# A graph network on one core: x's copies earlier in a slot, one leaky step a slot later, the fifth group in the first stage, and both turned heads of a pair copied by ScalarE

### Which function is being tuned?

```python
# first part: 8 heads
xp = x @ W_proj                                   # xh: its 8 slices of 32 columns
scores = leaky_relu(a_src[:, :, :, None] + a_dst[:, :, None, :] + b_att, 0.2)
att = softmax(where(A > 0, scores, -1e30))        # per head, 128 x 128
x = layernorm(x + relu(att @ xh))
x_in = x
# second part, l = 0, 1, 2
scores = leaky_relu(si[:, :, None] + sj[:, None, :] + attn_b[l], 0.2)
agg = softmax(where(A or identity, scores, -inf)) @ x
h = layernorm(x + agg) * g1[l] + beta1[l]
ff = gelu(h @ W1[l] + b1[l]) @ W2[l] + b2[l]
x = layernorm(h + ff) * g2[l] + beta2[l]
# end
out = layernorm(x_in + x)
```

### What was edited?

x of group 4 is loaded earlier (behind the second layer's W2), turned in slot -2 and projected in the first half of slot -1, with the banks of the groups before it. In the first slots ScalarE copies the odd turned heads too (`headT`), which VectorE copied; the attention's leaky step comes behind the two head leaky steps in slots with q = 1, and the exponential likewise at q = 2; VectorE takes `max_and_shift` ahead of `normalize("n1")`. In the later slots ScalarE's copies of x (`xT_part`, `xh_part`) stand ahead of the gelu of the same step, and the leaky step of the head scored at step 6 moves from step 7 to step 1 of the next slot, behind that step's gelu.

```diff
--- before.py
+++ after.py
@@ -188,10 +188,10 @@
 
 
         def x_bank(k, part):
-            return ([Z, V1] if k < TEAM else [V0, V1] if k == TEAM else [Z, T])[part]
+            return ([Z, V1] if k <= TEAM else [Z, T])[part]
 
         def project_bank(k, g):
-            return up_bank[g % 2] if k < TEAM else HB
+            return up_bank[g % 2] if k <= TEAM else HB
 
         agg_bank = [Z, Z, T, T]
 
@@ -222,7 +222,6 @@
         s_edge1 = sem("self_edges_ready")
         s_hb = sem("heads_bank_filled")
         s_hb_free = sem("heads_bank_read")
-        s_hb_odd = sem("odd_heads_bank_read")
         s_proj = sem("projected")
         s_src = sem("xh_and_src_ready")
         s_xb = sem("x_bank_filled")
@@ -300,10 +299,7 @@
 
         def hT_read(n):
 
-
-            if n < TEAM * H:
-                return (s_hb_odd, n // 2 + 1) if n % 2 else (s_hb_free, n // 2 + 1)
-            return s_hb_free, n + 1 - TEAM * H // 2
+            return s_hb_free, n + 1
 
         def turn_bank(n):
             return V0 if n < TEAM * H and n % 2 else HB
@@ -413,8 +409,9 @@
                         load_w1(b)
                 if j >= FIRST + 2:
                     load_w2(j - FIRST - 2)
+                if j == FIRST + 2:
+                    load_x(TEAM)
                 if heads_of(j + 1, 0) is not None:
-                    load_x(heads_of(j + 1, 0))
                     load_adj(heads_of(j + 1, 0))
                 if heads_of(j, 0) is not None:
                     head_terms_out(heads_of(j, 0))
@@ -676,31 +673,27 @@
                     head_exp(k, q, 2 * q)
                     head_exp(k, q, 2 * q + 1)
                     headT(k, 2 * q)
-                    if q < 2 and xk < TEAM:
+                    if q < 2:
                         xh_part(xk, 2 * q)
+                    headT(k, 2 * q + 1)
+                    if q < 2:
                         xh_part(xk, 2 * q + 1)
-                    if q == 3 and xk + 1 < TEAM:
+                    if q == 3 and xk < TEAM:
                         xT_part(xk + 1, 0)
                         xT_part(xk + 1, 1)
-                    if q == 1 and later:
-                        leaky(*later)
-                    if q == 2:
-                        if after:
-                            for part in range(KD):
-                                nT_part(*after, part)
-                        if later:
-                            exponential(*later)
+                    if q == 2 and after:
+                        for part in range(KD):
+                            nT_part(*after, part)
                     if q + 1 < PAIRS:
                         head_leaky(k, 2 * q + 2)
                         head_leaky(k, 2 * q + 3)
                     elif k + 1 < TEAM:
                         head_leaky(k + 1, 0)
                         head_leaky(k + 1, 1)
-                if xk == TEAM:
-                    for part in range(2):
-                        xT_part(xk, part)
-                    for g in range(G):
-                        xh_part(xk, g)
+                    if q == 1 and later:
+                        leaky(*later)
+                    if q == 2 and later:
+                        exponential(*later)
                 if after:
                     act.wait_ge(s_bias, 1)
                     gelu_part(*after, 0)
@@ -716,22 +709,24 @@
                 for f in range(FT):
                     if done and f < len(done[2]):
                         headT(done[0], done[2][f])
+                    if xk is not None and f == 3:
+                        xT_part(xk, 0)
+                        xT_part(xk, 1)
+                    if xk is not None and f in (4, 5):
+                        xh_part(xk, f - 4)
                     if now and f < 5:
                         gelu_part(*now, f + 3)
                     if after and f == 5:
                         gelu_part(*after, 0)
-                    if f in (2, 3, 6) and scored(j, f) and f < 5:
+                    if f == 1 and scored(j - 1, 6):
+                        head_leaky(*scored(j - 1, 6))
+                    if f in (2, 3) and scored(j, f):
                         head_leaky(*scored(j, f))
                     if f == 3 and later:
                         leaky(*later)
                     if f == 4 and after:
                         for part in range(KD):
                             nT_part(*after, part)
-                    if xk is not None and f == 3:
-                        xT_part(xk, 0)
-                        xT_part(xk, 1)
-                    if xk is not None and f in (4, 5):
-                        xh_part(xk, f - 4)
                     if f == 5:
                         if later:
                             exponential(*later)
@@ -751,8 +746,6 @@
                             gelu_part(*after, 1)
                         if later:
                             probsT(*later)
-                        if scored(j, 6):
-                            head_leaky(*scored(j, 6))
                         if after:
                             gelu_part(*after, 2)
 
@@ -798,15 +791,13 @@
             def project(k, g, turned=0):
 
                 pe.wait_ge(s_xb_free, KD * k + g // 2 + 1)
-                if k < TEAM:
+                if k <= TEAM:
 
                     wait(pe, s_src, k * G + max(g - 1, 0))
                 else:
                     pe.wait_ge(s_src, k * G + g)
                     if g == 0:
                         pe.wait_ge(*hT_read(turned - 1))
-                        if turned == TEAM * H:
-                            pe.wait_ge(*hT_read(turned - 2))
                 c = slice(g * P, (g + 1) * P)
                 for d in range(KD):
                     mm = pe.matmul(project_bank(k, g)[:, 0:PW], xT[:, d, c], wp[:, d, :],
@@ -915,25 +906,21 @@
                         if q == 2:
                             turn_norm(*after)
                         if q == 3:
+                            pe.wait_ge(s_src, (TEAM + 1) * G)
                             up(*after, 0)
                             up(*after, 1)
-                    if xk < TEAM and q < 2:
+                    if q < 2:
                         project(xk, 2 * q)
-                    if xk + 1 < TEAM and q == 3:
+                    if xk < TEAM and q == 3:
                         turn_x(xk + 1, 0)
                         turn_x(xk + 1, 1)
                     turn_head(k, 2 * q + 1, 0)
                     head_sum(k, q, EARLY[q], 0)
-                    if xk < TEAM and q < 2:
+                    if q < 2:
                         project(xk, 2 * q + 1)
                     for b, f in pieces[4 * q:4 * q + 4]:
                         weights_bias(b, f)
                     head_sum(k, q, EARLY[q], 1)
-                if xk == TEAM:
-                    for part in range(2):
-                        turn_x(xk, part)
-                    for g in range(G):
-                        project(xk, g, TEAM * H)
                 if later:
                     if after:
                         pe.wait_ge(s_nT_lo, rank[after] * KD + KD)
@@ -1088,11 +1075,6 @@
                 dve.scalar_tensor_tensor(top0[:, k % 2, hs, :], finite0[:, hs, :], SLOPE, finite0[:, hs, :],
                                          ALU.mult, ALU.min).then_inc(s_htop, 1)
 
-            def headT(k, h):
-                n = k * H + h
-                dve.wait_ge(s_hb, n + 1)
-                dve.tensor_copy(turned(n), turn_bank(n)[:, :]).then_inc(s_hb_odd, 1)
-
             def take_heads(k, b, heads):
                 n = len(heads) * G
                 dve.wait_ge(s_hsum, k * H + heads[-1] + 1)
@@ -1224,8 +1206,7 @@
                     pair(xk, 1)
                     return
                 for q in range(PAIRS):
-                    headT(k, 2 * q + 1)
-                    if q == 1 and xk < TEAM:
+                    if q == 1:
                         head_terms_ready(xk)
                     if q + 2 < PAIRS:
                         pair(k, q + 2)
@@ -1238,10 +1219,10 @@
                     if q == 0 and after:
                         attention_sums(*after)
                     if q == 1:
+                        if later:
+                            max_and_shift(*later)
                         if after:
                             normalize("n1", rank[after], xs[:, after[0] % RS, :, :])
-                        if later:
-                            max_and_shift(*later)
                         if lk is not None:
                             heads_stats(lk)
                     if q == 2:
@@ -1261,8 +1242,6 @@
                             for g in range(G):
                                 src_dst(*latest, g)
                             turn_dst(*latest)
-                if xk == TEAM:
-                    head_terms_ready(xk)
 
             def slot(j):
                 before, now, after, later, latest = (unit(j + i) for i in range(-1, 4))
```

### What did one profiled run look like?

How to read it: one execution, slowest core, us unless ns; L and a number is a source line. 1 busy time by engine, 2 the same in 40 slices (tenths; PEclk the granted TensorE clock), 3 DMA queues, 4 the chain that set the end, 5 groups by cost and what they waited for, 6 DMA issues and landing times.

```text
span 1854.0 us, 27607 instructions
## 1 busy us (share of the span) xinstructions
PE 1679.3 (91%) x8353; PEld 1429.4 (77%) x8353; DVE 1303.8 (70%) x4974; ACT 1034.3 (56%) x2494; POOL 844.7 (46%) x1001
## 2 busy tenths in 40 slices
PE   4866899989999999999999999999999899999995
PEld 3755778878787887878777778777878788888884
DVE  2467477757678786765858887585767878666676
ACT  4676465665566556656655665575566563444431
POOL 1321254554464444444545434463454553644563
PEclk8576899999999999999999999999999999999998
DMA  5323111102011110101101121110101000000001
GB/s 196 98 96 99 41 41 41 35 7 73 9 41 52 35 52 29 49 33 41 41 26 38 41 69 35 41 41 21 55 7 47 29 30 23 12 7 12 12 2 45
DMA packets 60980, 78.85 MB, mean 43 GB/s; under 512 B 8712, under 2 KB 36640, under 8 KB 60832
## 3 DMA queue, kind: packets, MB, share of 16 engines
q1 hardware_dynamic: 60288, 76.54, 13.1%
q10 hardware_dynamic: 416, 0.52, 0.1%
q0 software_dynamic: 128, 0.02, 0.0%
HBM read 68.31 MB, written 8.75 MB: 42 GB/s over the span
## 4 chain that ended last, share of the span: by engine, by line
PE 60%; ACT 22%; DVE 11%; issue 5%; POOL 1%; DMA 1%; ACTq 0%; SPq 0%; POOLq 0%; DVEq 0%
PE bank L892 22%; ACT w L620 7%; PE bank L768 7%; PE bank L770 7%; PE bank L769 7%; PE bank L837 5%; PE bank L856 4%; ACT w L610 4%; PE bank L812 3%; PE bank L825 3%; DVE w L1054 2%; ACT L643 2%; ACT w L643 2%; DVE xs L1123 2%; PE bank L865 2%
## 5 line engine op out<-in xcount | busy, mean ns | idle before, releaser
L892 PE MATMUL bank<-w,gelu 128*128 128x256 f32 x3072 | 730.0, 381 | 1.4 <-DVE xs L1193 1.2
L892 PEld LDWEIGHTS bank<-w,gelu 128*128 128x128 f32 x3072 | 571.8, 190 | 80.1 <-DVE xs L1193 2.2
L660 ACT ACTIVATE gelu<-bank,bias 128x512 f32<-128x512 f32 x384 | 263.5, 687 | 636.4 <-PE bank L770 634.4
L768 PE MATMUL bank<-nT_hi,w_hi 128*128 128x512 f32 x768 | 375.4, 489 | 28.4 <-ACT gelu L660 20.5
L770 PE MATMUL bank<-nT_hi,w_lo 128*128 128x512 f32 x768 | 306.6, 399 | 0.0
L769 PE MATMUL bank<-nT_lo,w_hi 128*128 128x512 f32 x768 | 306.5, 399 | 0.0
L483 POOL TENSOR_TENSOR rstd_n<-vareps_n,half_neg 128x4 f32<-128x4 f32 x96 | 108.1, 1126 | 342.4 <-DVE vareps_n L1117 342.4
L1043 DVE TENSOR_TENSOR nT_lo<-bank,nT_hi 128x512 fp32r<-128x512 f32 x96 | 62.0, 686 | 262.4 <-ACT nT_hi L654 262.4
L507 POOL TENSOR_TENSOR xs<-xs,gamma 128x256 f32<-128x256 f32 x192 | 151.9, 791 | 199.8 <-PE bank L865 199.8
L1054 DVE CUSTOM_DVE_ANT_0 w<-w,edge 128x128 f32<-128x128 f32 x704 | 211.9, 356 | 17.1 <-DMA w<-head_terms 16.5
L620 ACT ACTIVATE w<-w,top,edged 128x128 f32<-128x128 f32 x512 | 203.2, 481 | 0.0
(11 more groups left out here) (106 smaller groups left out, 2358.1 us busy)
## 6 DMA issues: line engine op xcount, KB each, us to landing
w<-head_terms SPq DMA_DIRECT2D x128, 256.0 KB, 3.8
w<-unit_terms SPq DMA_DIRECT2D x48, 256.0 KB, 3.2
xin<-in_x_dram SPq DMA_DIRECT2D x16, 512.0 KB, 5.8
out_dram<-xs SPq DMA_DIRECT2D x16, 512.0 KB, 3.2
adj_in<-in_adj_dram SPq DMA_DIRECT2D x16, 256.0 KB, 5.9
w<-in_L_gnn_W_dram SPq DMA_DIRECT2D x3, 1024.0 KB, 7.5
unit_terms<-endsT SPq DMA_DIRECT2D x192, 0.5 KB
xs<-in_L_gnn_W_dram SPq DMA_DIRECT2D x4, 512.0 KB, 7.3
```

The costliest lines, as they stand in the source:

```text
L660: act.activation(gelu[:, e % RG, :], up_bank[f % 2][:, :], ACT.Gelu, bias=bias1[:, l * FT + f:l * FT + f + 1]).then_inc(s_g, 1)
L768: pe.matmul(dst, a_hi, b_hi, start=first, stop=False)
L892: mm = pe.matmul(half(down_bank[g], g), gelu[:, e % RG, c], w2[:, l, f, :], start=f == 0 and g % 2 == 0, stop=f == FT - 1 and g % 2 == 1)
```

### What were the times without the change?

| what | value |
|---|---|
| time, median of 3 runs | 1853.58 us |
| the profiled execution's own time | 1855.85 us |
| its span | 1854.0 us |
| TensorE matmul busy | 1679.3 us (91%) |
| VectorE busy | 1303.8 us (70%) |
| ScalarE busy | 1034.3 us (56%) |
| GpSimd busy | 844.7 us (46%) |
| TensorE busy from 50 to 200 us | 108.8 us of 150 |
| TensorE busy from 300 to 1500 us | 1125.4 us of 1200 |

### What happened to the run time?

New time over old: 0.9667, so faster.

| | before | after |
|---|---|---|
| time, median | 1854.4 us (4 runs, 1851.58 to 1855.8) | 1792.11 us (4 runs, 1792.04 to 1793.32) |
| ratio to before, 95% interval | | 0.9667 (0.9651 to 0.9684) |
| span of the profiled execution | 1854.0 us | 1790.3 us |
| first copy of turned probabilities behind the first stage | 205.5 us | 202.4 us |
| from there to the last such copy | 1578.2 us | 1517.5 us |

The kernel became 62.3 us faster. The last two rows of the table are starts of ScalarE's copy of the turned probabilities, of which there is one in each slot: they part the gain of the two traces into 3.1 us in the first stage and 60.6 us behind it (the parts add up to the difference of the spans, 63.7 us).

The account below looks back on a forecast made before the run. Behind the first stage TensorE was taken to set the time, losing short waits for ScalarE. The terms 20.5 + 21 + 9 - 3 = 47.5 us gave 1806 us, with a range of 1785 to 1833 us.

Parts of the forecast that it names:

- the cost of ScalarE's added copies in the first stage: First stage: 16 copies of 0.59 us, 9 us, plus about 1 us of waiting in each of eight pairs; 17 us added.
- the term of the clock: Later slots, behind the wait for x: clock 0.66 for 5 us in 11 slots, 18.7 us lost; half, 9 us, counted back.
- The wait for the copy of x: 11 later slots projecting x: TensorE's waits of 1.86 us for ScalarE's copy, 20.5 us in all, expected gone.
- The wait for the turned head: Start of 22 later slots: TensorE waits about 1.08 us behind a leaky step; 21 us of 25.9 counted as gained.
- The first stage loses 3 us: First stage: 17 us added on ScalarE against about 14 us back; stays where it is, give or take 8 us.
- The strongest way to the other side: First stage grows 20 us; later slots wait as long for the gelu behind the copies; 1868 us; chance of slower 0.07.

### Why the prediction had the direction and the causes, and was 14 us short

The main cause of the 62.3 us is that TensorE, which sets the time of the slots behind the first stage, no longer waits there for two copies that ScalarE made too late, one of the turned x and one of a turned head. With the copies of x put earlier alone, the kernel took 1820.0 us, 35.3 us less; with the head leaky step moved alone it took 1833.7 us, 21.6 us less; with the first stage's part alone 1851.5 us, 3.9 us less. The first two are 57 of the 61 us that the parts sum to. One term of the prediction's sum was mis-sized, the cost of ScalarE's added copies in the first stage (17 us forecast, 9 measured), one was left out, and the term of the clock came out near by luck.

- *The wait for the copy of x, 20.5 us, goes.* This held: 11 waits of 1.86 us before, none after. The prediction left out the wait that stands behind the same copies, 11 times 0.3 us for the ends (the terms of the heads' scores, copied from the same bank as the projected x), 3.5 us in all, which went as well; about a quarter of the gap between forecast and result is this term that was not in the sum.
- *The lower clock behind that wait, counted as 18.7 us of which half comes back.* The amount was nearly right by luck, since both numbers behind it were off and their errors cancel. The clock was 0.66 in six of the 11 slots, not in all; a slot with it is 1.60 us longer than one without (42.48 against 40.88 us), so there were 9.6 us to be had there, and with the wait gone the clock was 1.00 in 11 of 11 slots, both in the whole change and with the x copies alone. With only the leaky step moved, and with only the first stage's part, the wait of 1.86 us stayed and the clock was 0.66 behind it in six of 11 again. So these falls hang on this wait. Some came back elsewhere: from 210 us on the clock fell seven times before and twice after (both at a wait of 3.2 us for VectorE's nT_lo); with the x copies alone it still fell four times. What a fall at nT_lo costs is not so clear (those slots took 36.2 to 37.4 us with one and 36.1 to 36.5 without), so that the net gain of the clock is an estimate of 8 to 10 us. Taking one slot for all eleven was the weak point: the rows of the other ten show both 0.66 and 1.00.
- *The wait for the turned head gives 21 of its 25.9 us.* The size held, and the prediction gave no reason for the 4.9 us that it left standing. All 24 waits went, 25.9 us; 3.1 came back as a longer wait for VectorE's nT_lo (7.9 to 11.0 us) and 1.0 as waits for xs, which VectorE writes too, and the step alone measured 21.6. That the two remainders agree is in part luck.
- *The first stage loses 3 us: 17 us for ScalarE's added copies, 14 us back.* This step failed on one size. What comes back held: without the added copies the stage's part gives 13 us. The prediction took 5 us of it from the attention's wait for VectorE's maximum and 9 us from the fifth group's x at the end of the stage; in the traces of the kernel before and of the one without the added copies, the stretch up to the last pair is 4.0 us shorter and the end 10.6 us. The copies were mis-sized: putting the odd heads back on VectorE made the kernel 9.2 us faster, so they cost 9 and not 17. The prediction charged all 16 with 0.59 us and eight of them with another 1 us of waiting. The traces show 1.32 us for the third pair of a slot, which has no projection, 0.4 to 0.5 us for the last one, and next to nothing for the first, which has one (11.71 us against 12.06 without the copy in one slot, 0.6 us more in another), because ScalarE is waiting for the projection there in any case. In the last slots of the stage a pair cost more, up to 2.8 us, with a lower TensorE clock for longer; which of the two brought the other about is open. With 9 in place of 17, the sum for the stage is a gain of 5 us, near the 3.9 that were measured.
- *The strongest way to the other side, that the gelu behind the copies becomes TensorE's new wait.* It did not: that wait went from 20.5 to 18.2 us, and the 2.3 us are the one in the first slot behind the stage, 2.13 us, which the stage's part removed. ScalarE was idle for 1.21 us ahead of the moved copy, so nothing was pushed back by it. The 1868 us given for this case do not follow from its terms: 20 us more than 1853.6 is 1873.6.

Together: 47.5 us were forecast. The measured sizes differ by 6.9 us in the first stage (3.9 in place of -3), 5.8 us in the copies of x with the clock (35.3 in place of 29.5) and 0.6 us in the turned head; 1.5 us are left between the parts and the whole, within the intervals. That makes 14.8 us, and 62.3. The time forecast, 1806 us, was 14 us too long, and 1792.1 us lies in the range of 1785 to 1833 us.

The Trainium skill's "TensorE: Matmul & The Clock Gate", in "What's actually happening", says that the gate judges TensorE's activity in windows that run on their own and are not started by the kernel. By that rule the same wait lowers the clock in one slot and not in another, depending on when it comes; the traces agree, with six of 11 slots in the kernel before and six of 11 with the leaky step moved, of which only two are the same. In the three traces that have this wait, 33 slots, the changes of the clock lie on one even grid in time through the whole trace, and sorted by where the end of the wait lies on it, the 18 slots with a fall and the 15 without do not mix; each fall began 0.3 to 1.3 us behind the end of the wait. The Trainium skill's "ScalarE: Activation LUTs", in "What ACT_TABLE_LOAD costs", puts an activation with constant scale and bias at 186 ns and 0.833 ns for each element, which makes an estimate of 0.61 us for 512 elements; the turned heads' copies took 0.57 to 0.61 us here.

### What carries over to other kernels?

Where one engine sets the time and waits a microsecond or two in each round for a copy, look at what stands ahead of that copy in the other engine's program: moving the copy ahead of work that nobody waits for yet cost nothing here, where that engine had 1.2 us of idle time ahead of it. Count each wait per round, the small ones of the same chain and the slower clock behind it too, and look at every round before one is multiplied. Work handed to the engine on the path cost its duration and the waits it added only where that engine was not waiting already; when a change bundles such a move with good ones, measure it alone: here the whole was 3.3% faster and without that part it was 3.8%.

### What did the runs show of the hardware that was not expected?

A wait of 1.86 us in the middle of slots in which TensorE is otherwise busy was followed by a granted clock of 0.66 over 5 us in six of 11 cases and 1.00 in five, in each of the three kernels that have it, and products of 512 columns took 0.63 in place of 0.40 us while it lasted (1.2 in place of 2.4 GHz). Of the waits of 1.04 to 1.18 us for the turned head one in 24 did it in the kernel with the x copies alone, and none of 24 in the kernel before; of the three waits of 2.2 to 3.5 us for nT_lo that each kernel has, one to three did. Behind the waits of 1.86 us the cost is 1.60 us a case (a slot of 42.48 in place of 40.88 us), nearly as much as the wait itself.

The first 50 us are not the same from one execution to the next: with the same program there, the exponentials of the third pair began at 55.4 us in the kernel before, at 52.6 us with the x copies earlier and at 53.9 us with the leaky step moved. A difference of 3 us in the first stage is therefore to be taken from the medians and not from two traces.
